# Router statistics, weight splits and first rows moved from the route stage into the output stage

### What is the reference?

```python
x = x + _L1_xattn_ref(layernorm(x), ctx, ctx, ...)      # ends with ... @ wo_w: the output stage
xt = layernorm(x)                                       # from here on: the route stage
sh_mid = gelu(xt @ Wsh_up); shared_out = sh_mid @ Wsh_down           # 2 shared experts, 512 wide in all
probs = softmax(xt @ W_router)                          # 16 experts
top_v, top_i = top_k(probs, 2)
routed_out = sum over the two experts of top_v * (gelu(xt @ Wrt_up[e]) @ Wrt_down[e])
x = x + shared_out + routed_out
```

### What does the change do?

The split of the shared expert's weights and the router's norm become objects that live through both stages. In the output stage the statistics of tiles 0 to 13 are taken between the additions of the last rows, GpSimd makes the factors of groups 0 to 2 and the low parts of the router's and the shared up weights, and ScalarE makes all high parts and the normalized rows of groups 0 and 1. In the route stage ScalarE normalizes group 2 and VectorE group 3. All logits come ahead of the shared expert; they alternate between two PSUM banks, and are turned into the shared expert's two banks, from which VectorE copies them. The Exp of the softmax and the weighing move behind the slot loop. The slots' buffers lie in the memory of the normalized rows.

```diff
@@ output stage
+            router.pool_start(pool)
+            for part in kept.w_route:
+                pool.memset(part[:, :, E1:P].bitcast(F32), 0.0).then_inc(kept.pad_set, 1)
+            router.factors_on_pool(pool, 0)
+            shared.on_pool(pool, range(3))
+            router.factors_on_pool(pool, 1)
+            shared.on_pool(pool, range(3, 1 + KD))
+            router.factors_on_pool(pool, 2)
...
+            for n in range(2 * GT):
+                g, i = n // GT, n % GT
+                sp.wait_ge(router.normed[g], i + 1)
+                sp.dma_start(kept.xn_dram[n * P:(n + 1) * P, :], router.rows[g][:, i, :]).then_inc(router.row_stored[g][i], 16)
...
+            act.wait_ge(norm.normed, NT)
+            shared.on_scalar(act, range(len(shared.parts)))
+            for n in range(2 * GT):
+                act.wait_ge(router.offset_ready, n // GT + 1)
+                router.row_on_scalar(act, kept.x, n, router.rows[n // GT][:, n % GT, :])
...
-            for g in range(1, NG):
+            for g in range(1, NG - 1):
                 norms_and_gated(g, g % 2)
                 rows(g - 1)
-            rows(NG - 1)
+            norms_and_gated(NG - 1, 1)
+            rows(NG - 2, range(3))
+            router_stats(0, 3)
+            router.means_on_vector(dve, 0)
+            rows(NG - 2, (3,))
+            router_stats(4, 6)
+            rows(NG - 1, (0,))
+            router_stats(7, 8)
+            router.means_on_vector(dve, 1)
+            rows(NG - 1, (1,))
+            router_stats(9, 11)
+            router.means_on_vector(dve, 2)
+            rows(NG - 1, (2,))
+            router_stats(12, 13)
+            rows(NG - 1, (3,))
+            dve.wait_ge(row_added, NT)
@@ route stage, GpSimd
-            norm_factors(1)
-            split.on_pool(pool, range(1, 3))
-            norm_factors(2)
-            split.on_pool(pool, range(3, 1 + KD))
-            norm_factors(3)
+            router.factors_on_pool(pool, NG - 1)
             split.on_pool(pool, range(1 + KD, len(split.parts)))
@@ route stage, ScalarE
-            split.on_scalar(act, range(len(split.parts)))
-            normed_x(0)
-            normed_x(1)
             high_x(0)
             normed_x(2)
             high_x(1)
-            normed_x(3)
             logits_copy(0)
             high_x(2)
-            turned_logits(0)
             logits_copy(1)
             high_x(3)
-            turned_logits(1)
             logits_copy(2)
-            turned_logits(2)
-            gelu(0, 0)
             logits_copy(3)
-            turned_logits(3)
-            for j in range(1, NH):
-                gelu(0, j)
-            for j in range(NH):
-                gelu(1, j)
-            act.wait_ge(shifted, 2)
-            act.activation(... probs ... logits ..., ACT.Exp)
-            act.activation(... route_gate ..., ACT.Exp)
+            for g in range(BEFORE):
+                for j in range(NH):
+                    gelu(g, j)
...
             store(SLOTS - 1, 0)
+            act.wait_ge(shifted, 2)
+            act.activation(... probs ... logits ..., ACT.Exp)
+            act.activation(... route_gate ..., ACT.Exp)
@@ route stage, VectorE
 in best(g):
+                dve.wait_ge(logit_turned, g + 1)
+                dve.tensor_copy(flat(logits[:, g * GT:(g + 1) * GT, :]), up_bank[g % 2][:, 0:GT * E1]).then_inc(logits_ready, 1)
...
-            for g in range(NG):
-                x_stats(g)
             low_x(0)
+            router.stats_on_vector(dve, kept.x, range(NT - 2, NT))
+            router.means_on_vector(dve, NG - 1)
             low_x(1)
+            normed_x(3)
+            dve.wait_ge(set_pool, 2)
+            members(0, best(0))
             low_x(2)
-            members(0, best(0))
+            members(1, best(1))
             low_x(3)
-            members(1, best(1))
             members(2, best(2))
-            split_hidden(0, (0,))
             members(3, best(3))
-            split_hidden(0, (1,))
+            split_hidden(0, (0, 1))
             plan_rows()
...
-            weigh()
             turned_rows(1, 1)
...
             add_rows(1, (2, 3))
+            weigh()
             combine((0,))
@@ route stage, TensorE
             x_turns(0)
             x_turns(1)
             logits_part(0)
-            up_part(0, (0,))
             x_turns(2)
             turn_logits(0)
             logits_part(1)
-            up_part(0, (1,))
             x_turns(3)
             turn_logits(1)
             logits_part(2)
             turn_logits(2)
             logits_part(3)
             turn_logits(3)
-            up_part(0, (2,))
+            pe.wait_ge(logits_ready, NG)
+            up_part(0, (0,))
             count_members()
-            up_part(0, (3,))
+            up_part(0, (1, 2, 3))
             down_part(0)
-            up_part(1, (0, 1, 2))
+            up_part(1, (0,))
             sum_ids()
-            up_part(1, (3,))
+            up_part(1, (1, 2, 3))
             down_part(1, (0,))
```

More of the change, by code:

```diff
@@ L991, in rows_on_vector, with __init__, stats_on_vector, means_on_vector @@
                           ALU.subtract, ALU.mult).then_inc(self.normed, 1)
+class RouterNorm:
+    def __init__(self, mem):
+        self.stats, self.meanvar = mem.sb("route_stats", [P, NT, 6]), mem.sb("route_meanvar", [P, NT, 2])
+        self.vareps, self.minus_mean, self.minus_half, self.rstd, self.offset = (mem.sb("route_" + n, [P, NT]) for n in (
+            "vareps", "minus_mean", "minus_half", "rstd", "offset"))
+        self.rows = [mem.sb(f"route_rows{b}", [P, GT, D]) for b in range(2)]
+        self.stats_ready, self.meanvar_ready = mem.sem("route_stats_ready"), mem.sem("route_meanvar_ready")
+        self.half_set, self.vareps_ready = mem.sem("route_half_set"), mem.sem("route_vareps_ready")
+        self.rstd_ready, self.offset_ready = mem.sem("route_rstd_ready"), mem.sem("route_offset_ready")
+        self.normed = [mem.sem(f"route_normed{g}") for g in range(NG)]
+        self.row_stored = [[mem.sem(f"row5_stored{b}_{i}") for i in range(GT)] for b in range(2)]
+    def stats_on_vector(self, dve, x, tiles):
+        for n in tiles:
+            dve.bn_stats(self.stats[:, n, :], x[:, n, :]).then_inc(self.stats_ready, 1)
+    def means_on_vector(self, dve, g):
+        for n in range(g * GT, (g + 1) * GT):
+            dve.wait_ge(self.stats_ready, n + 1)
+            dve.bn_aggr(self.meanvar[:, n, :], self.stats[:, n, :]).then_inc(self.meanvar_ready, 1)
+    def pool_start(self, pool):
+        pool.memset(self.minus_half[:, :], -0.5).then_inc(self.half_set, 1)
+        pool.wait_ge(self.half_set, 1)
+    def factors_on_pool(self, pool, g):
+        part = slice(g * GT, (g + 1) * GT)
+        pool.wait_ge(self.meanvar_ready, g * GT + GT)
+        pool.tensor_scalar(self.vareps[:, part], self.meanvar[:, part, 1], LN_EPS, None, ALU.add).then_inc(self.vareps_ready, 1)
+        pool.tensor_scalar(self.minus_mean[:, part], self.meanvar[:, part, 0], -1.0, None, ALU.mult).then_inc(self.vareps_ready, 1)
+        pool.wait_ge(self.vareps_ready, 2 * g + 2)
+        pool.tensor_tensor(self.rstd[:, part], self.vareps[:, part], self.minus_half[:, part], ALU.pow).then_inc(self.rstd_ready, 1)
+        pool.wait_ge(self.rstd_ready, g + 1)
+        pool.tensor_tensor(self.offset[:, part], self.minus_mean[:, part], self.rstd[:, part], ALU.mult).then_inc(self.offset_ready, 1)
+    def row_on_scalar(self, act, x, n, out):
+        act.activation(out, x[:, n, :], ACT.Identity, scale=self.rstd[:, n:n + 1], bias=self.offset[:, n:n + 1]
+                       ).then_inc(self.normed[n // GT], 1)
+    def row_on_vector(self, dve, x, n, out):
+        dve.tensor_scalar(out, x[:, n, :], self.meanvar[:, n, 0:1], self.rstd[:, n:n + 1],
+                          ALU.subtract, ALU.mult).then_inc(self.normed[n // GT], 1)
@@ L1409, in output_stage @@
         w_out = mem.pair("w_out", [P, KD, D])
-        split = Split(mem, "out_w", [(io["wo"][k * P:(k + 1) * P, :], w_out[0][:, k], w_out[1][:, k], D) for k in range(KD)])
+        split = Split(mem, "out_w", [(io["wo"][k * P:(k + 1) * P, :], w_out[0][:, k], w_out[1][:, k], D) for k in range(KD)],
+                      raw=kept.router_norm.rows[1])
         norm = Norm(mem, "out_norm", GN_EPS, kept.passed)
+        shared, router = kept.shared_split, kept.router_norm
         gamma_beta = sb("gamma_beta", [P, 2, KD])
@@ L1500, in norms_and_gated, with rows @@
                 lo_part(g, slot, KD - 1)
-            def rows(g):
-                for i in range(GT):
+            def rows(g, tiles=range(GT)):
+                for i in tiles:
                     row = kept.x[:, g * GT + i, :]
@@ L1506, in rows, with router_stats @@
                     dve.tensor_tensor(row, row, row_bank[i][:, :], ALU.add).then_inc(row_added, 1)
+            def router_stats(first, last):
+                dve.wait_ge(row_added, last + 1)
+                router.stats_on_vector(dve, kept.x, range(first, last + 1))
             norms(0)
```

(83 more changed lines are left out.)

### What does the profiler show before the change?

How to read it: one execution, slowest core, us unless ns; L and a number is a source line. 1 busy time by engine, 2 the same in 40 slices (tenths; PEclk the granted TensorE clock), 3 DMA queues, 4 the chain that set the end, 5 groups by cost and what they waited for, 6 DMA issues and landing times. The chain is left out here.

```text
span 1091.6 us, 15047 instructions
## 1 busy us (share of the span) xinstructions
PE 917.8 (84%) x4446; PEld 724.3 (66%) x4447; DVE 725.9 (67%) x1233; ACT 482.0 (44%) x855; POOL 388.3 (36%) x332
## 2 busy tenths in 40 slices
PE   1148768889999999996698789689699999999998
PEld 1137546667877878774477667578577777777686
DVE  5978988647777777775744277587668455545457
ACT  3425343257888878786233455243742100000011
POOL 4522100027877877775200000020600222222175
PEclk9968889899999999999599899979899999999999
DMA  6210100031221212211100110110312676774377
GB/s 216 84 39 0 39 1 1 0 112 59 101 106 53 106 61 97 106 53 46 61 0 1 55 53 38 62 57 1 127 40 95 212 243 212 246 251 133 107 224 249
DMA packets 37256, 102.17 MB, mean 94 GB/s; under 512 B 5136, under 2 KB 6160, under 8 KB 34640
## 3 DMA queue, kind: packets, MB, share of 16 engines
q1 hardware_dynamic: 22832, 66.76, 17.3%
q0 software_dynamic: 6320, 20.71, 6.5%
q10 hardware_dynamic: 8064, 14.21, 3.6%
HBM read 80.82 MB, written 20.84 MB: 93 GB/s over the span
## 5 line engine op out<-in xcount | busy, mean ns | idle before, releaser
L764 POOL TENSOR_TENSOR expert_hid<-expert_prod,expert_gates 128x512 f32<-128x512 f32 x128 | 212.8, 1668 | 65.8 <-DVE expert_prod L842 64.3
L842 DVE TENSOR_TENSOR expert_prod<-up,expert_relu 128x512 f32<-128x512 f32 x128 | 88.0, 687 | 72.7 <-ACT expert_relu L802 72.7
L1728 POOL DMA_INDIRECT slot_rows<-xn_scratch,slot_token x47 | 45.0, 958 | 182.4 <-PE turn L2135 134.6
L797 ACT ACTIVATE expert_relu<-gate 128x512 f32<-128x512 f32 x128 | 76.5, 598 | 48.9 <-PE gate L61 48.2
L833 DVE TENSOR_TENSOR expert_hidp_lo<-expert_hid,expert_hidp_hi 128x512 fp32r<-128x512 f32 x128 | 96.0, 751 | 0.1
L1788 ACT ACTIVATE slot_mid_t<-up 128x256 f32<-128x256 f32 x47 | 18.0, 383 | 168.6 <-PE up L2148 168.6
L2158 PE MATMUL row<-w_ring,slot_mid_t 128*128 x188 | 88.3, 593 | 0.0
L790 ACT ACTIVATE expert_hidp_hi<-expert_hid 128x512 fp32r<-128x512 f32 x128 | 80.2, 627 | 3.8 <-POOL expert_hid L764 1.9
L802 ACT ACTIVATE expert_relu<-expert_relu 128x512 f32<-128x512 f32 x128 | 79.7, 623 | 0.1
L1982 DVE COPY slot_y<-row 128x512 f32<-128x512 f32 x47 | 32.5, 691 | 42.2 <-PE row L2158 42.2
L59 PE MATMUL gate<-latent_p_hi,expert_w_hi 128*128 128x512 f32 x128 | 52.1, 407 | 9.8 <-DVE expert_prod L842 6.4
(11 more groups left out here) (360 smaller groups left out, 2463.7 us busy)
## 6 DMA issues: line engine op xcount, KB each, us to landing
expert_gates<-gate_scratch SPq DMA_DIRECT2D x16, 1024.0 KB, 5.3
y_scratch<-slot_y ACTq DMA_DIRECT2D x47, 256.0 KB
w_ring<-in_wrt_up SPq DMA_DIRECT2D x16, 512.0 KB, 3.9
w_ring<-in_wrt_down SPq DMA_DIRECT2D x16, 512.0 KB, 5.6
expert_raw<-in_experts SPq DMA_DIRECT2D x16, 384.0 KB, 3.1
x_rows<-in_x SPq DMA_DIRECT2D x4, 1024.0 KB, 5.4
ctx_t<-in_ctx_t SPq DMA_DIRECT2D x4, 1024.0 KB, 5.2
ctx_raw<-in_ctx_t SPq DMA_DIRECT2D x4, 1024.0 KB, 4.8
```

The source lines that it names most:

```text
L764: pool.tensor_tensor(hid[:, m % 4], prod[:, m % 2], gates[:, i, g * GW:(g + 1) * GW], ALU.mult).then_inc(hid_ready, 1)
L797: act.activation(relu[:, m % 2], gate_bank[m % 2][:, :], ACT.Relu).then_inc(relu_done, 1)
L842: dve.tensor_tensor(prod[:, m % 2], up_bank[m % 2][:, :], relu2[:, m % 2], ALU.mult).then_inc(prod_ready, 1)
L1728: pool.indirect_dma_start(rows[:, s % 2, :], None, kept.xn_dram, bass.IndirectOffsetOnAxis(slot_token[:, s:s + 1], 0)).then_inc(fetched[s ...
```

### How long did it take before?

| what | value |
|---|---|
| median of 3 runs | 1096.36 us (1095.71 to 1097.13) |
| the profiled execution's own time | 1093.28 us |
| its span | 1091.6 us |
| mean granted clock of TensorE | 0.943 |
| TensorE busy | 917.8 us (84%) |
| VectorE busy | 725.9 us (67%) |
| ScalarE busy | 482.0 us (44%) |
| GpSimd busy | 388.3 us (36%) |

### What was predicted before the run?

The change was to act between the output stage's end and the slot loop, with loop and tail bound by TensorE. Slot 1's products come 10.8 us earlier, so 1096.4 - 10.8 = 1085.5 us, range 1082.5 to 1089.5.

### Did it help?

The edit hardly moved the run time (-0.44%).

The change made the kernel slightly faster, by less than half of what was forecast: 1092.19 us median of 7 runs (1088.88 to 1094.13) against 1096.38 us of 7 runs before (1095.71 to 1098.59). The ratio is 0.9956, 95% interval 0.9942 to 0.9970, so 4.2 us are gained; 10.8 were forecast.

What follows compares the result with a forecast made beforehand.

Steps and rivals of the forecast that it cites:

- The head start: Output stage: statistics, weight splits and eight rows fill idle engine time, so the first logit product starts near 775, not 787 us.
- The end of the output stage: Despite the work added there, the output stage ends where it did, 770.5 us, and the route stage's transposes start at 770.6.
- The step that failed: Route stage, dependencies laid out: TensorE waits some 4 us in all, last logits turned near 794.5, members counted near 798 us.
- Behind the logits: Up to slot 1: shared-expert chunks give back 5.5 us, planning waits about 3.5; products start near 842.8 instead of 853.64 us.
- The way to slower: Route stage: TensorE's gaps lower its clock, 20 us of transposes and logits take 40, ending near 1105 us; slower had chance 0.03.
- Exp and weighing: Taking the weighing off the way to slot 1 removes 0.9 us; behind loop and tail products both cost 0 to 0.9 us.
- The loop: The slot loop, like the tail, is bound by TensorE; Exp and weighing fit behind products there, costing 0 to 0.9 us.

### Why was the prediction wrong?

The forecast was 1085.5 us, a gain of 10.8 us, in a range of 1082.5 to 1089.5; measured were 1092.2 us, a gain of 4.2 us with an interval of the ratio from 0.9942 to 0.9970. The direction was right and the size was not.

- **The head start.** The forecast said that statistics, splits and eight normalized rows fit into idle time of the output stage and that TensorE then starts at once in the route stage. It does: it was busy for 12.40 of the first 13.1 us there, against 3.57 before. With this part of the change alone, and the old order behind it, the kernel took 1085.65 us, 10.5 us less than before. The head start is the cause of the gain.
- **The end of the output stage.** The forecast let the stage end where it did. From GpSimd's first operation of the stage to the beginning of the next stage it took 69.0 us, 67.8 before: 1.2 us lost. In the last group VectorE's four rows took 2.61 us instead of 1.92, with GpSimd's two new memsets of 0.47 us beside them, and GpSimd's last factors ended 0.4 us behind VectorE's last addition. No run took the memsets away.
- **The step that failed.** The forecast laid out the queues of the route stage with no term for engines that delay each other, and with the fall of TensorE's clock at nothing in its sum. It gave TensorE 20 us of transposes and logits and some 4 us of waits, and had the last logits turned near 794.5 us, 24 us behind the stage's beginning; it was 29. The waits were 5.0 us, the work took 23.9. The four rows of group 3, given to VectorE, took 4.90 us instead of 1.91, because GpSimd split the down weights at the same time, and all behind them in VectorE's queue came later. TensorE then stood idle for 3.44 us in one piece, and its granted clock was 0.50 in the next 4.6 us, which at the upper level would be 2.3 us of work. With GpSimd's split held back until the members are made, and nothing else changed, the rows took 1.91 us, the clock stayed at 1.00, and TensorE needed 24.5 us from the first transposes to the last turned logits, 2.4 of them waits, where the changed kernel needed 28.9. The stretch from the first transposes to slot 2 fell from 81.45 to 76.40 us, and the kernel took 1087.08 us. This conflict, with the wait and the half clock that it brought, is the main cause of the shortfall: 5.1 of the 6.7 us by which the time missed the forecast. Counted from the beginning of the route stage, the products of slot 1 then come 10.6 us earlier than in the kernel before (72.5 against 83.1 us), where the forecast had 10.8; in the changed kernel it was 6.2. About as much as the other 1.6 us is seen in two places of the traces: the 1.2 us at the end of the output stage, and 0.6 us behind the beginning of the last slot (61.5 us with the split held, 60.9 before), whose cause stays open.
- **Behind the logits.** From the last turned logits to the products of slot 1 the forecast had 48.3 us; it was 47.9 us in the changed kernel. What slot 1 missed by, counted from the beginning of the route stage, lies ahead of them.
- **It was to be seen.** The trace of the kernel before held the same operation beside a GpSimd subtraction, four rows in 2.85 us, and without one, in 1.92 us. The forecast took no row from that place. The Trainium skill's page "SBUF — State Buffer", section "Who interferes with whom", says that VectorE and GpSimd share one pair of memory ports. By this section of the Trainium skill a VectorE operation in a two-port mode, which `tensor_scalar` can enter, and a GpSimd operation exclude each other, and so do one with two SBUF inputs and a GpSimd operation that reads SBUF; the later one waits for all of the earlier. The traces agree, though none shows the mode itself: a row, which is a `tensor_scalar`, took 0.54 us alone and 1.51 to 1.58 us beside the split, and the comparison that marks the picked experts (two SBUF inputs) 0.29 and 1.32 us. By the same section of the Trainium skill a VectorE operation outside these modes with at most one SBUF input does not contend. The traces agree here too: the low parts taken from PSUM took 1.28 us for two beside the split, and 1.28 to 1.29 without it.
- **The way to slower.** The forecast named a fall of the clock over the whole 20 us of transposes and logits, to 1105 us. The clock did fall, but TensorE worked at the lower level for only some 5.4 us, behind one wait of 3.44 us.
- **Exp and weighing.** The forecast had 0.9 us won ahead of the slots and 0 to 0.9 lost in the tail. With both put back the kernel took 1092.78 us, no difference in the medians; in the trace slot 2 came 1.1 us later, counted from the first transposes, and the time from the beginning of the last slot to the end fell from 62.2 to 61.5 us, against 60.9 before.
- **The loop.** Of unchanged length, as forecast: 173.03 or 173.04 us from slot 2 to the last slot in every trace. One fetch of slot rows landed 6.30 us after its issue in the changed kernel and held slot 2 back by 0.7 us; in the kernels traced with the split held or the rows on ScalarE it did not.

Open is what keeping the old order is worth by itself. Between the kernel with only the output stage's part (75.70 us from the first transposes to slot 2) and the one with the split behind the members (76.40 us) 0.7 us are left, and they differ in several things at once. Open is also why the kernel whose split was held only until the rows were made gained 4.7 us in the median over the changed one, where its trace shows 0.7 us in that stretch.

### What carries over to other kernels?

When work moves to VectorE, check the durations of its form beside whatever GpSimd does at that time, not its duration alone; a spread within one form in the old trace (2.85 and 1.92 us for four rows) is the warning. As an estimate from these traces, each VectorE operation of the forms below that meets a GpSimd subtraction of 128x512 costs 1 us more: three rows met one, and the four took 3.0 us longer. Work that nobody waits for, here a split of 5 us whose result is first read some 28 us later, belongs where the other engine is idle, and one wait puts it there. A wait of TensorE can cost twice, once as the wait and once as the half clock behind it, as the 3.44 us did here.

### What did the runs show of the hardware?

- Beside GpSimd's subtractions of 128x512, VectorE's rows, and its operations with two SBUF inputs, took about 1 us longer, whatever their own length: rows of 128x512 0.54 us alone and 1.51 to 1.58 beside one, a subtraction with two SBUF inputs of 128x512 0.69 and 1.80, comparison and sum for the members 0.29 and 1.32, 0.22 and 1.17. Subtractions that read one input from PSUM kept their length (1.28 us for two).
- A stretch in which TensorE was busy for 0.46 of 3.90 us was followed by 4.60 us at a granted clock of 0.50. In three other traces shorter waits in the route stage, of 2.47, 1.52 and 1.48 us, were also followed by a stretch at the lower level. With the wait ahead of the transposes of group 3 cut to 0.40 us, and no other over 0.7 us up to the last turned logits, the clock was 1.00 throughout.
- Identical work ahead of the output stage ended between 702.79 and 707.74 us in the eight traces, more than the whole measured gain of the change.
